# A rebuilt opening, and the input norm of the two 64-wide attentions moved inside them

## The diff under test

The three blocks of the opening become one block, `setup()`. x is loaded in four parts and the context in two, each with a signal of its own; SyncE loads these, ScalarE loads what the opening and the first attention need, and all other loads are issued by SyncE inside `attention64(0)` (`later_loads`). The context transposes and the state-space coefficients run in the same block. The calls of `norm_stage()` ahead of `attention64(0)` and `attention64(2)` go, and `attention64` computes the norm itself: for two groups ahead of its loop, and for each of the other six inside it, spread over the batches of an earlier group (moments, spread, normalising, transposes), where the transposes share the two PSUM banks of the query, key and value products. The norm and router stages behind the attentions stay.

```diff
+                @block.sync
+                def _(sp):
+                    sp.dma_start(x[:, 0:8, :], x_src[:, 0:8, :]).then_inc(x_in_ok[0].sem, 16)
+                    for h in range(2):
+                        sp.dma_start(ctx_in[:, 16 * h:16 * h + 16, :], ctx_src[:, 16 * h:16 * h + 16, :]).then_inc(ctx_in_ok[h].sem, 16)
+                    for h in range(1, 4):
+                        sp.dma_start(x[:, 8 * h:8 * h + 8, :], x_src[:, 8 * h:8 * h + 8, :]).then_inc(x_in_ok[h].sem, 16)
...
                 @block.scalar
                 def _(act):
+                    load(act, dt, column("L3_xattn_log_dt"), s4_ok)
+                    for k, name in enumerate(("A_re", "A_im", "C_re", "C_im")):
+                        load(act, s4_in[:, k, :], t[f"L3_xattn_{name}"], s4_ok)
+                    load(act, gates[:, 0:4], row("g_xattn", 4, P), gates_in)
+                    load(act, gates[:, 4:8], row("g_ffn", 4, P), gates_in)
+                    load(act, router2_in[:], t["L2_ffn_router_w"], small_in)
+                    load(act, textmask_in[:], t["mask_BxS_bf1"], small_in)
+                    attention_weights(act, 0, ld)
+                    act.wait_ge(*s4_ok(loads[s4_ok]))
                     act.activation(dt, dt, ACT.Exp).then_inc(acted.sem, 1)
                     act.wait_ge(*acted(1))
                     act.activation(decay, a_re, ACT.Exp, scale=dt).then_inc(acted.sem, 1)
+                    act.wait_ge(*gates_in(loads[gates_in]))
+                    act.activation(gates[:, :], gates[:, :], ACT.Tanh).then_inc(acted.sem, 1)
                     act.wait_ge(*made(9))
                     act.activation(sine, angle, ACT.Sin)
                     act.activation(cosine, quarter, ACT.Sin).then_inc(acted.sem, 1)
+                    for g in range(0, NG, 2):
+                        act.wait_ge(*ctx_in_t(g + 1))
+                        act.copy(ctxT[:, g * GK:(g + 1) * GK], banks[g][0:CD, 0:GK])
+                    act.copy(router[2][:], banks[0][:, GK:GK + E])
...
+                    for g in range(1, NG, 2):
+                        dve.wait_ge(*ctx_in_t(g + 1))
+                        dve.tensor_copy(ctxT[:, g * GK:(g + 1) * GK], banks[g][0:CD, 0:GK])
+                        if g == 1:
+                            dve.tensor_copy(tokmask[:], banks[1][:, GK:GK + B])
+                    dve.wait_ge(*ld(80))
+                    gated_weights(dve, 0)
...
         def attention64(...):
+            LAST = B + 1
+
+            def head_group(m, c):
+                g = (m + 1) // G + 2
+                return [g] if (m + 1) % G == c and g < NG else []
...
@@ TensorE
+                        elif kind == "t":
+                            pe.wait_ge(*xn_ok(g + 1))
+                            for j in range(G):
+                                ins = pe.transpose(unit_bank[r % 2][:, j * P:(j + 1) * P], xn[:, j, :], ident[:])
...
+                    unit("t", 0, 0)
+                    unit("t", 1, 0)
                     for c in range(4):
                         unit("q", 0, c)
                         unit("k", 0, c)
...
                             project(behind)
+                        for h in head_group(m, 3):
+                            unit("t", h, 0)
@@ ScalarE
+                    def tokens_in(g):
+                        act.wait_ge(*turned(g + 1))
+                        act.copy(xnT[:, g * GT:(g + 1) * GT], bank_of(("t", g, 0))[:, :]).then_inc(xnT_ok.sem, 1)
+                    tokens_in(0)
+                    tokens_in(1)
...
                             values(ahead)
+                        for h in head_group(m, 3):
+                            tokens_in(h)
@@ VectorE
+                    def token_moments(g):
+                        if n == 0 and g % 2 == 0:
+                            dve.wait_ge(*x_in_ok[g // 2](16))
+                        for j in range(G):
+                            ins = dve.bn_stats(all_stats[:, g * G + j, :], x[:, g * G + j, :])
+                        ins.then_inc(moments_ok.sem, 1)
+
+                    def token_spread(g):
+                        dve.wait_ge(*moments_ok(g + 1))
+                        r = slice(g * G, g * G + G)
+                        join_halves(dve, chain, all_stats[:, r, :], all_moments[:, :, r], all_mean[:, r], all_spread[:, r], False)
+
+                    def normalise_in(g):
+                        dve.wait_ge(*rstd_ok(g + 1))
+                        after(dve, turned, g)
+                        for j in range(G):
+                            b = g * G + j
+                            ins = dve.tensor_scalar(xn[:, j, :], x[:, b, :], all_mean[:, b:b + 1], all_rstd[:, b:b + 1], ALU.subtract, ALU.mult)
+                        ins.then_inc(xn_ok.sem, 1)
+
+                    token_moments(0)
+                    token_spread(0)
+                    token_moments(1)
+                    token_spread(1)
+                    normalise_in(0)
+                    normalise_in(1)
...
                             residual(behind)
+                        for h in head_group(m, 0):
+                            token_moments(h)
+                        for h in head_group(m, 1):
+                            token_spread(h)
+                        for h in head_group(m, 2):
+                            normalise_in(h)
@@ GpSimd
+                    def power(g):
+                        pool.wait_ge(*spread_ok(g + 1))
+                        r = slice(g * G, g * G + G)
+                        pool.tensor_tensor(all_rstd[:, r], all_spread[:, r], minus_half[:], ALU.pow).then_inc(rstd_ok.sem, 1)
+                    power(0)
+                    power(1)
                     for m in range(B):
...
+                        for g in head_group(m, 2):
+                            power(g)
@@ order of the blocks
-        norm_stage()
-        attention64(0)
+        attention64(0, prefetch=later_loads)
...
-        norm_stage()
         attention64(2)
```

More of the change, by code:

```diff
@@ L131, in bass_flamingo @@
         ld, later = sig("loaded"), sig("loaded_later")
-        loads = {ld: 0, later: 0}
+        loads = {ld: 0, later: 0, sig("s4_in"): 0, sig("small_in"): 0, sig("gates_in"): 0}
         def load(eng, dst, src, signal=later):
@@ L153, in bass_flamingo @@
         ctx_in = big_b[0:KEYS, 0:B * CD].rearrange("p (b c) -> p b c", c=CD)
[L154 to L229, removed]
@@ L230, in bass_flamingo @@
-        const.close(2)
-        for name in STARTED:
-            sig(name).close(1)
+        ctx_in_ok = [sig(f"context{h}_in") for h in range(2)]
+        x_in_ok = [sig(f"x{h}_in") for h in range(4)]
+        s4_ok, small_in, gates_in = sig("s4_in"), sig("small_in"), sig("gates_in")
+        const, ffn0 = sig("const"), sig("ffn0")
+        ctx_in_t, masks_ok = sig("ctx_transposed"), sig("textmask_ready")
         def gated_weights(dve, n):
@@ L250, in _ @@
                     gated_weights(dve, 2)
[L253 to L285, removed]
@@ L286, in bass_flamingo, with attention_weights @@
-        ctx_in_t.close(NG)
-        def state_space():
+        def attention_weights(eng, n, signal):
+            w, wo_in = att_w[n], t[f"L{n}_xattn_Wo"]
+            load(eng, w["wq"][:], t[f"L{n}_xattn_Wq"], signal)
+            load(eng, w["wk"][:], t[f"L{n}_xattn_Wk"], signal)
+            load(eng, w["wv"][:], t[f"L{n}_xattn_Wv"], signal)
+            load(eng, w["wo"][:], wo_in.rearrange("(c p) n -> p c n", p=P), signal)
+            load(eng, w["bo"][:], row(f"L{n}_xattn_bo", P, P), signal)
@@ new lines, in later_loads @@
+        def later_loads(sp):
+            sp.dma_start(l0_gate.rearrange("p (e f) -> p e f", e=E), t["L0_ffn_w_gate"].rearrange("e d f -> d e f")).then_inc(ffn0.sem, 16)
+            sp.dma_start(l0_up.rearrange("p (e f) -> p e f", e=E), t["L0_ffn_w_up"].rearrange("e d f -> d e f")).then_inc(ffn0.sem, 16)
+            sp.dma_start(l0_down, t["L0_ffn_w_down"].rearrange("e f d -> (e f) d").rearrange("(c p) d -> p c d", p=P)).then_inc(ffn0.sem, 16)
+            for n in (1, 2):
+                attention_weights(sp, n, later)
+            load(sp, columns[:, 0:1], column("L3_xattn_D_skip"))
+            load(sp, bq1[:], column("L1_xattn_bq"))
+            load(sp, bk1[:], column("L1_xattn_bk"))
+            load(sp, bv1[:], column("L1_xattn_bv"))
+            load(sp, router[0][:, 0:E], t["L0_ffn_w_router"])
+            load(sp, router[0][:, E:2 * E], t["L0_ffn_w_gating"])
+            load(sp, router[1][:], t["L1_ffn_router_w"])
+            load(sp, router[3][:], t["L3_ffn_Wg"])
+            load(sp, gamma2[:], column("L2_ffn_ln_gamma"))
+            load(sp, beta2[:], column("L2_ffn_ln_beta"))
+            load(sp, mod_gate[:], row("L3_xattn_mod_gate", 1, P))
+            for c, (name, offset) in enumerate((("L3_xattn_g_ffn", 0), ("L3_xattn_b_ffn", 0), ("L3_xattn_b2", 0), ("L3_ffn_be", 0),
+                                                *(("L3_xattn_b1", P * k) for k in range(4)))):
```

(95 more changed lines are left out.)

## The computation

```python
x = x + tanh(g_xattn[0]) * L0_xattn(layernorm(x), ctx_768, ...)   # 8 heads of 64
x = x + tanh(g_ffn[0])   * L0_ffn(layernorm(x), ...)              # 8 experts, product router
x = x + tanh(g_xattn[1]) * L1_xattn(layernorm(x), ctx_768, ...)   # 16 heads of 8
x = x + tanh(g_ffn[1])   * L1_ffn(layernorm(x), ...)              # top 6 of 8
x = x + tanh(g_xattn[2]) * L2_xattn(layernorm(x), ctx_768, ...)   # 8 heads of 64
x = x + tanh(g_ffn[2])   * L2_ffn(layernorm(x), ...)              # top 2
x = x + tanh(g_xattn[3]) * L3_xattn(layernorm(x), ctx_768, ...)   # 4 heads of 32, top 32 keys, S4D
x = x + tanh(g_ffn[3])   * L3_ffn(layernorm(x), ...)              # first choice, capacity 128

def L0_xattn(x, context, Wq, Wk, Wv, Wo, bo):                     # L2_xattn is the same
    q, k, v = heads(x @ Wq), heads(context @ Wk), heads(context @ Wv)
    attn = softmax(einsum('bihd,bjhd->bhij', q, k) * 64 ** -0.5)
    return merge(einsum('bhij,bjhd->bihd', attn, v)) @ Wo + bo
```

## The kernel as it stood

| what | value |
|---|---|
| median of three runs | 2891.46 us (2888.68 to 2898.08) |
| the profiled execution: its time, its span | 2893.3 us, 2891.6 us |
| PE busy, share of the span | 2441.4 us, 84% |
| DVE busy | 1644.8 us, 57% |
| ACT busy | 1082.9 us, 37% |
| POOL busy | 1081.6 us, 37% |
| mean granted TensorE clock | 0.887 |

### One profiled run, no edit

The page is one execution under the profiler, slowest core; times in us unless marked ns, Lnnn a source line. Parts: engine busy times, 40 slices in busy tenths (PEclk is TensorE's granted clock), DMA queues, the critical chain, the costliest instruction groups (busy, mean ns, idle before and its releaser), DMA issues. The chain is left out here.

```text
span 2891.6 us, 44286 instructions
## 1 busy us (share of the span) xinstructions
PE 2441.4 (84%) x13859; PEld 1573.6 (54%) x13859; DVE 1644.8 (57%) x4329; ACT 1082.9 (37%) x2150; POOL 1081.6 (37%) x1464
## 2 busy tenths in 40 slices
PE   0799699999999968885979994999999999658865
PEld 0477556666666636564435774665555655336323
DVE  1667533333333357776246665467887877732665
ACT  0355222222222226552224551566556655310221
POOL 0233378880000026663342332355455555410331
PEclk9899799999999969996989996999999999655785
DMA  7000000000000020000220000000000000022001
GB/s 184 1 1 1 1 1 1 0 0 2 0 0 0 0 69 26 2 2 1 74 44 1 1 1 0 1 1 1 1 1 1 1 1 1 1 59 58 0 0 29
DMA packets 48880, 41.09 MB, mean 14 GB/s; under 512 B 11681, under 2 KB 38060, under 8 KB 48716
## 3 DMA queue, kind: packets, MB, share of 16 engines
q1 hardware_dynamic: 45555, 32.69, 4.5%
q10 hardware_dynamic: 3120, 6.29, 0.7%
q0 software_dynamic: 48, 0.13, 0.0%
HBM read 36.74 MB, written 2.36 MB: 14 GB/s over the span
## 5 line engine op out<-in xcount | busy, mean ns | idle before, releaser
L1238 DVE TENSOR_TENSOR big_b<-big_b,psum 128x512 f32<-128x512 f32 x256 | 176.0, 688 | 428.5 <-PE psum L1193 372.7
L1213 ACT ACTIVATE big_b<-psum 128x512 f32<-128x512 f32 x256 | 152.8, 597 | 514.1 <-PE psum L1191 514.1
L1182 PEld LDWEIGHTS psum<-big_a,big_b 128*128 128x128 f32 x2048 | 268.6, 192 | 121.5 <-issue 121.5
L1191 PE MATMUL psum<-xnT,big_a 128*128 (+1 forms) x512 | 264.0, 597 | 9.0 <-PEq L1044 9.0
L1182 PE MATMUL psum<-big_a,big_b 128*128 128x128 f32 x2048 | 269.6, 275 | 0.0
L470 POOL TENSOR_TENSOR all_rstd<-all_spread,minus_half 128x4 f32 x56 | 56.3, 1039 | 553.3 <-DVE all_spread L434 553.2
L1193 PE MATMUL psum<-xnT,big_a 128*128 (+1 forms) x512 | 262.4, 594 | 0.0
L1640 PEld LDWEIGHTS psum<-big_b,big_a 128*128 128x128 f32 x1600 | 209.4, 196 | 67.0 <-issue 62.6
L1910 POOL TENSOR_TENSOR big_a<-big_a 128x512 f32<-128x512 f32 x100 | 128.6, 1286 | 307.3 <-DVE big_a L1890 237.1
L738 POOL TENSOR_TENSOR big_b<-big_b 128x960 f32<-128x960 f32 x64 | 114.6, 1791 | 308.2 <-DVE big_b L712 308.2
L1640 PE MATMUL psum<-big_b,big_a 128*128 128x128 f32 x1600 | 219.8, 282 | 0.0
(11 more groups left out here) (354 smaller groups left out, 5017.2 us busy)
## 6 DMA issues: line engine op xcount, KB each, us to landing
big_b<-expert_weights SPq DMA_DIRECT2D x64, 128.0 KB, 3.1
big_a<-kernel_pad SPq DMA_DIRECT2D x8, 1024.0 KB, 10.0
big_a<-in_L_ffn_w_gate_dram ACTq DMA_DIRECT2D x1, 2048.0 KB, 11.8
big_a<-in_L_ffn_w_up_dram ACTq DMA_DIRECT2D x1, 2048.0 KB, 17.2
out_dram<-x SPq DMA_DIRECT2D x8, 256.0 KB, 2.3
big_a<-in_L_ffn_down_w_dram SPq DMA_DIRECT2D x1, 1536.0 KB, 8.0
big_b<-in_ctx_dram SPq DMA_DIRECT2D x1, 1440.0 KB
wq<-in_L_xattn_Wq_dram SPq DMA_DIRECT2D x2, 256.0 KB, 4.2
```

The lines of the kernel that those rows point to most:

```text
L1182: ins = pe.matmul(sum_bank[order.index(e) % SUMS][:, j * P:(j + 1) * P], hidden[c % HIDDEN][r, j * P:(j + 1) * P], parts[c][2][r, :], star ...
L1191: pe.matmul(gate_bank[c % 2][:, :], gate, tokens, start=True, stop=True).then_inc(g_made.sem, 1)
L1213: act.activation(acted[c % 2], gate_bank[c % 2][:, :], ACT.Silu).then_inc(silu_ok.sem, 1)
L1238: dve.tensor_tensor(hidden[c % HIDDEN], acted[c % 2], up_bank[c % 2][:, :], ALU.mult).then_inc(h_ok.sem, 1)
```

## Forecast, written ahead of the run

Two stretches without attention work were taken to bound the kernel, with PE nearly always busy inside the attention. Savings of 65 and 17.6 us less 8 lost give 74.6; 2891.5 - 75 = 2817 us, range 2804 to 2830.

## Timing with the edit

Run time went down by 2.7%.

The changed kernel takes 2815.05 us (2814.15 to 2817.73, four runs) against 2894.39 us beside it on the same chip (2888.68 to 2898.08): 79.3 us less by the medians. The ratio is 0.9729, its 95% interval 0.9709 to 0.9749, which is 73 to 84 us of the time before. The profiled execution has a span of 2813.0 us against 2891.6 us.

What follows compares the result with a forecast made beforehand.

Steps and rivals of the forecast that it cites:

- The opening: Before the first attention: one block with work overlapping the loads ends at 23 us; first query product near 33, not 97.58.
- The head of the attention: From first statistics to first query product, two groups' norm takes 9.7 us instead of 27.3; 17.6 saved at the second attention.
- The price in the loop: In both attention loops, PE sets the batch time; the added norm work costs 4 us each, 8 us lost in all.
- The term of the transposes: In the attention loop: four more transposes on PE cost 0.5 us, six times over, 3 us per attention if PE is full.
- The term of the delays: In the attention loop: delayed hand-overs raise 3 us to 4; VectorE's 1.0 to 1.5 us steps mostly fit its idle time.
- The strongest way to the other side: In the loops: shared PSUM banks stall 6.6 us per group, twelve times, 79 us; end 2896 (same 0.01, slower 0.01).

## Afterwards

### Why the prediction was right

The change was forecast at 2817 us, in a range of 2804 to 2830; it took 2815.05 us. The main cause of the gain: before the change, TensorE waited through an opening in which loads, transposes and coefficient steps stood one behind the other, and then for the norm of all 32 tiles. The new opening alone saves 45.5 us (2844.64 against 2890.18 us), the norm inside the two attentions alone 28.8 us (2861.35 against 2890.18 us), together 74.3 us. The whole change saves 79.3 us by the medians, of which the traces place 74.9 in the stages that it touches.

- **The opening.** The forecast was that the order of the work, and not the arrival of its input at 24.75 us, held the first query product at 97.58 us, and that one block with the loads running beside the work would end at 23 us. This held: VectorE's last step in it ended at 22.84. The coefficient chain started at 11.10 instead of the estimated 9 and ended at 19.43 instead of 18.
- **What in the opening counts.** The forecast named SyncE's issue of loads, whose last starts at 50.62 us, and the serial order behind it. With SyncE's later loads alone moved into the attention the first query product came 21.2 us earlier and the kernel took 2870.46 against 2890.18 us. There ScalarE's issue of three big loads ended at 29.87 us and held the block's end once SyncE was free, a second holder that the forecast did not name. The other 24.4 us of the opening's gain are these issues and the serial order; how they share them was not tested.
- **The head of the attention.** Right, a bit too dear: the norm of two groups instead of eight was forecast at 9.7 us from the first statistics to the first query product, and took 8.47 at both attentions, against 27.3 for the norm stage. Statistics and joins of two groups took 4.0 us, not 4.9. The first query product of the kernel stands at 31.61 us, not 33. The first attention starts 66.0 us earlier where 65 were forecast, and the stretch ahead of the second is 18.9 us shorter where 17.6 were.
- **The price in the loop.** This step was mis-sized. The norm of the other six groups rides in the attention's loop, and the forecast was 3 us of transposes and 1 us of delays for each attention, because VectorE's 1.0 to 1.5 us for a group's statistics, joining or normalising would mostly fit the idle time behind the residual. From the first query product to the last multiply of the probabilities on GpSimd the attentions lost 5.38 and 4.63 us; from first to last multiply the two loops lost 5.35 and 5.32, and ahead of its first multiply the second attention gained 0.7. The term of the transposes held: with them alone in the loop the loss was 2.6 us. The term of the delays did not: with VectorE's part alone (GpSimd's power with it) the loss was 3.9, so VectorE too sets the loop's length, which the forecast had given to TensorE. The idle time behind the residual had been only 0.81 us in a batch. And GpSimd's multiply runs beside it: there the four normalising steps take 2.80 us instead of 1.11, and the first joining step 1.16 instead of 0.17. Moved to a place where GpSimd is idle the normalising takes 1.11 us, and the loop 1.7 us less.
- **The strongest way to the other side**, a stall of a whole batch for each group because the transposes share two PSUM banks with the products, would have cost 6.6 us for each group and did not come: four batches, with one group's norm in them, took 27.0 us against 26.4.
- **How the sum came out.** 74.6 us were forecast. The traces give 66.0 + 18.9 - 5.4 - 4.6 = 74.9: the stretches up to the first query products won 2.3 us more than forecast and the attentions lost 2.0 more. That these two errors cancel is luck. The spans differ by 3.7 us more, in stages that the change doesn't touch. 2.1 us of them lie in `feed_forward3`, the feed-forward of the last layer, with a granted clock of 0.81 instead of 0.77 over its like stretch; over all traces of this case that stage took 160.1 to 166.6 us, whether or not the kernel had the change. For the rest no cause was shown.

The Trainium skill, DMA: Bandwidth & Descriptors, section Issuing engines are not separate DMA queues, says that issuing from several engines saves only the sequencer's issue time, which it calls usually small beside the transfer. In this case the issue time is large: some 30 loads took 0.43 us or more each on SyncE before the block could end, from 21.32 to 51.24 us, with the input already landed by 24.75. Issued later, they let the first query product start 21.2 us earlier. For such an opening the measurement decides and not the page's "usually".

### What to carry to other kernels

Where blocks end with a barrier, look in the opening for the last engine that is still issuing loads, and move every load that the next stages don't need behind the start of the real work; then look for the next holder: here ScalarE's three loads stood behind SyncE's. A norm ahead of a pipelined stage needs only its first groups done before the stage starts, and the rest can ride in the loop, here at about 5.3 us for six groups, 0.9 us each. Before placing VectorE steps in a gap, measure the gap, and see what GpSimd does there: a `tensor_scalar` from SBUF and a `tensor_tensor` with two SBUF inputs grew beside GpSimd's multiply here, while `bn_stats` did not.

### What the runs showed that I had not expected

- A join step of 4 columns took 1.16 us beside GpSimd's 1.79 us multiply and 0.17 alone; the first normalising step 1.87 us and 0.34 alone. Both ended with the multiply. VectorE's reading of PSUM (`TENSOR_REDUCE`, 1.15 us) and its statistics (0.86 us for four) took the same time beside the multiply as without it.
- TensorE reads as busy for all of the loop's steady part, though four batches take 27.0 us in the changed kernel and 0.2 less with VectorE's part left out. Sixteen batches of the changed kernel, and of the one without VectorE's part (columns: stretch, its length, busy us and instructions of PE, PEld, DVE, ACT and POOL, granted clock, DMA share, GB/s):

```profile
84.70:192.80 108.10, 108.10 (x883) 77.61 (x882) 93.95 (x161) 60.10 (x100) 39.38 (x36) 1.00 0.01 1
```

```profile
84.70:192.00 107.30, 107.30 (x882) 77.43 (x881) 73.85 (x96) 60.55 (x102) 35.23 (x32) 1.00 0.00 1
```

- At the granted clock of 1.00 (2.4 GHz) both hold 100% busy over four periods of 27.0 and 26.8 us with 883 and 882 matmuls: a busy share of 100% does not prove that nothing can be won. The profile models the ends of matmuls, so that small waits between them need not show.
